# Comparison row and edge weights of a graph network's one-hots held in a PSUM bank

**Profiler page.** How to read it: one execution, slowest core, us unless ns; L and a number is a source line. 1 busy time by engine, 2 the same in 40 slices (tenths; PEclk the granted TensorE clock), 3 DMA queues, 4 the chain that set the end, 5 groups by cost and what they waited for, 6 DMA issues and landing times.

```text
span 11525.5 us, 144036 instructions
## 1 busy us (share of the span) xinstructions
PE 7443.9 (65%) x41494; PEld 6087.0 (53%) x41494; DVE 4772.4 (41%) x10826; ACT 1489.8 (13%) x2477; POOL 8123.8 (70%) x7855
## 2 busy tenths in 40 slices
PE   6777777778888888788888883344444443333334
PEld 3555545557777777677777773333333333333333
DVE  5444444455555555544444555323323340010102
ACT  3111111121111111422222221100000000000000
POOL 0777777757777777477777770677777757777775
PEclk9666666668888888999999996555555555555555
DMA  6111212122222222455555552211111121111112
GB/s 232 55 56 55 56 54 56 55 63 73 76 76 76 76 75 72 135 175 175 177 177 180 174 179 74 63 49 49 49 49 49 49 54 52 52 52 52 52 52 63
DMA packets 676580, 991.42 MB, mean 86 GB/s; under 512 B 276236, under 2 KB 483916, under 8 KB 676270
## 3 DMA queue, kind: packets, MB, share of 16 engines
q0 software_dynamic: 251008, 515.91, 15.3%
q1 hardware_dynamic: 425344, 473.35, 13.9%
q10 hardware_dynamic: 144, 1.32, 0.0%
HBM read 749.61 MB, written 240.34 MB: 86 GB/s over the span
## 4 chain that ended last, share of the span: by engine, by line
POOL 48%; issue 20%; PE 17%; DVE 6%; DMA 5%; DVEq 1%; POOLq 1%; ACT 0%; ACTq 0%; SPq 0%
POOL WORK L593 46%; PE BANK L1629 6%; PE BANK L1485 5%; DMA WORK<-tab,IDX 4%; POOL cells L553 2%; PE BANK L1617 2%; DVE WORK L1254 2%; PE BANK L1607 1%; PE BANK L1599 1%; DVE A L1212 1%; DMA cells<-WORK,IDX 1%; PE BANK L1439 1%; PE BANK L1440 1%; DMA tab<-WORK 1%; DVE WORK L860 0%
## 5 line engine op out<-in xcount | busy, mean ns | idle before, releaser
L593 POOL DMA_INDIRECT WORK<-tab,IDX x6272 | 6400.1, 1020 | 2312.7 <-issue 2207.8
L1485 PE MATMUL BANK<-WORK 128*128 128x80 f32 x9408 | 2130.7, 420 | 2805.4 <-DMA WORK<-tab,IDX 2805.4
L1485 PEld LDWEIGHTS BANK<-WORK 128*128 128x128 f32 x9408 | 2017.3, 325 | 3047.4 <-issue 2379.0
L553 POOL DMA_INDIRECT cells<-WORK,IDX x1568 | 1666.2, 1063 | 546.1 <-issue 472.8
L970 DVE TENSOR_TENSOR A<-A,BANK 128x80 f32 x784 | 185.6, 237 | 2886.9 <-PE BANK L1485 2779.6
L1559 PEld LDWEIGHTS BANK<-WORK 128*128 128x128 f32 x6272 | 841.6, 210 | 490.0 <-DVE WORK L1153 325.4
L1559 PE MATMUL BANK<-WORK 128*128 128x80 f32 x6272 | 842.2, 293 | 244.0 <-DVE WORK L1153 242.6
L1629 PE MATMUL BANK<-A,WORK 128*128 128x129 f32 x4800 | 702.7, 308 | 266.4 <-DVE WORK L1254 266.4
L1629 PEld LDWEIGHTS BANK<-A,WORK 128*128 128x128 f32 x4800 | 665.0, 221 | 283.6 <-DVE WORK L1254 283.6
L1538 PE MATMUL BANK<-B2S,ONES 128*128 128x128 bf16 x3136 | 708.0, 226 | 0.0
L953 DVE TENSOR_TENSOR WORK<-IOB,DREL 128x640 f32<-128x640 bf16 x784 | 637.3, 818 | 31.5 <-issue 26.3
(11 more groups left out here) (211 smaller groups left out, 8906.0 us busy)
## 6 DMA issues: line engine op xcount, KB each, us to landing
A<-cells SPq DMA_DIRECT2D x160, 975.0 KB
WORK<-tab,IDX POOLq DMA_INDIRECT x6272, 2.5
A<-in_rbf SPq DMA_DIRECT2D x196, 512.0 KB
tab<-WORK SPq DMA_DIRECT2D x100, 512.0 KB, 2.6
cells<-WORK SPq DMA_DIRECT2D x50, 780.0 KB, 6.1
A<-drow_d SPq DMA_DIRECT2D x196, 160.0 KB
tab<-WORK SPq DMA_DIRECT2D x100, 256.0 KB, 2.3
cells<-WORK,IDX POOLq DMA_INDIRECT x1568
```

What stands on the lines that cost most here:

```text
L553: pool.indirect_dma_start(cells, bass.IndirectOffsetOnAxis(IDX[:, j // 2, c:c + 1], 0), ring2[:, j, t, :], None).then_inc(rows_out[j], 16)
L593: pool.indirect_dma_start(ring[:, j, t, :], None, tabs[p], bass.IndirectOffsetOnAxis(IDX[:, j // 2, c:c + 1], 0))\
L1485: last = mm(BANK[4 + j % 2][:, 0:W], ring[:, j, t, :], sel[:, j % 2, t, :], start=(t == 0), stop=(t == GT - 1))
```

**Starting point.**

- time, median of three (lowest to highest): 11531.68 us (11530.45 to 11557.65)
- the profiled execution: time, span: 11527.42 us, 11525.5 us
- busy: PE, PEld, DVE, ACT, POOL: 65%, 53%, 41%, 13%, 70%
- chain that ended last: POOL, issue, PE, DVE, DMA: 48%, 20%, 17%, 6%, 5%
- gathers (L593): count, busy, mean, idle before: 6272, 6400.1 us, 1020 ns, 2312.7 us (2207.8 by issue)
- scatters (L553): count, busy, mean, idle before: 1568, 1666.2 us, 1063 ns, 546.1 us (472.8 by issue)
- compare of destinations (L953): count, mean: 784, 818 ns
- POOL in 10200 to 10700 us (pass 4): 379.26 us busy, 397 instructions

**Computes.**

```python
h = relu(layernorm(x)); x = x + L0(h, edge_weight, src, dst, edge_type)       # relational convolution
h = relu(layernorm(x)); x = x + L1(h, edge_vec, edge_length, src, dst)        # MLP of the edge length times gathered rows
h = relu(layernorm(x)); x = x + L2(h, src, dst, rbf)                          # msg = m(rbf) * Wxh[dst], summed by src
h = relu(layernorm(x)); x = x + L3(h, src, dst)                               # two convolutions with degree norms

# in L0, L1, L3: rows of a table are gathered by src and summed by dst, e.g.
msg = table[src] * edge_norm[:, None]
agg = jax.ops.segment_sum(msg, dst, num_segments=N)
# in L2 the sum goes the other way: rows by dst, summed by src (the edges are not sorted by src)
```

**Change tried.** One PSUM bank, 7, is not used by TensorE in passes 0, 3 and 4, and it is cleared of use in pass 2 by having both halves of the cell sums go through bank 6 (after the last part, through banks 6 and 5). The row of numbers is copied there, in fp32 instead of bf16, ahead of passes 0, 3 and 4; in pass 0 VectorE copies the 32 edge weights of each iteration there too; in pass 2 the row of wanted numbers lies there. The compares and the product by the weights read them from the bank. Pass 1 still reads the row in SBUF, as TensorE writes bank 7 there.

```diff
+        iota_p = BANK[7][:, 0:P]
+        ew_p = BANK[7][:, P:P + IT]
+        wanted = BANK[7][:, 0:P]
...
-        wanted = A0[:, 11324:11452]
...
-            def select(p, i, j, g):
+            def select(p, i, j, g, i_all=None):
...
-                eq = v.tensor_tensor(at, IOB[:, 0:W].unsqueeze(1).to_broadcast([P, GT, W]),
+                numbers = IOB if p == 1 else iota_p
+                eq = v.tensor_tensor(at, numbers[:, 0:W].unsqueeze(1).to_broadcast([P, GT, W]),
                                      group_tiles(DREL, i, j).unsqueeze(2).to_broadcast([P, GT, W]), ALU.is_equal)
                 if p == 0:
                     eq.then_inc(s_wsel, 1)
                     v.wait_ge(s_wsel, g + 1)
-                    eq = v.tensor_tensor(at, at, group_tiles(ew_t, i, j).unsqueeze(2).to_broadcast([P, GT, W]), ALU.mult)
+                    v.wait_ge(ew_ok, i_all + 1)
+                    eq = v.tensor_tensor(at, at, ew_p[:, GT * j:GT * j + GT].unsqueeze(2).to_broadcast([P, GT, W]), ALU.mult)
...
-                v.tensor_tensor(oh0[:, j % 2], IOB[:, 0:NB].unsqueeze(1).to_broadcast([P, GT, NB]),
+                v.tensor_tensor(oh0[:, j % 2], iota_p[:, 0:NB].unsqueeze(1).to_broadcast([P, GT, NB]),
...
             def first_pass():
...
+                step(v.tensor_copy(iota_p, IOB[:, :]))
...
                         n = r * ITS + i
+                        v.tensor_copy(ew_p, ew_t[:, ds(IT * i, IT)]).then_inc(ew_ok, 1)
...
             def plain_pass(p):
 
                 deg = DEG[:, 1]
+                step(v.tensor_copy(iota_p, IOB[:, :]))
...
-                                                           IOB[:, 0:wide].unsqueeze(1).to_broadcast([P, GT, wide]),
+                                                           iota_p[:, 0:wide].unsqueeze(1).to_broadcast([P, GT, wide]),
...
-            def add_cells(u, cu, s):
+            def add_cells(u, cu, s, bank=6):
...
-                found = BANK[6 + s][:, 0:(b1 - b0) * (FEAT + 1)].rearrange("p (b f) -> p b f", f=FEAT + 1)
+                found = BANK[bank][:, 0:(b1 - b0) * (FEAT + 1)].rearrange("p (b f) -> p b f", f=FEAT + 1)
...
-                            add_cells(2 * i + k, cu, s)
+                            add_cells(2 * i + k, cu, s, 6 - s)
...
-            def cell_sums(cu, k, s):
+            def cell_sums(cu, k, s, bank=6, adds=2):
 
                 pe.wait_ge(match_ok, 2 * cu + s + 1)
-                pe.wait_ge(cell_add, 2 * cu + s + 1)
+                pe.wait_ge(cell_add, 2 * cu + s + adds)
...
-                    to = BANK[6 + s][:, (b - b0) * (FEAT + 1):(b - b0 + 1) * (FEAT + 1)]
+                    to = BANK[bank][:, (b - b0) * (FEAT + 1):(b - b0 + 1) * (FEAT + 1)]
...
-                            cell_sums(units_done(q, SPANS) + 2 * i + k, k, s)
+                            cell_sums(units_done(q, SPANS) + 2 * i + k, k, s, 6 - s, 1)
```

More of the change, by code:

```diff
@@ L252, in gnn_kernel @@
             sem(n) for n in ("s_dstl", "s_rows16", "s_rows_out", "s_rank", "s_rank_out"))
-        blocks_ok, rank_mm, prod_ok, rank_ok, rt_ok, s_nq = (
-            sem(n) for n in ("blocks_ok", "rank_mm", "prod_ok", "rank_ok", "rt_ok", "s_nq"))
+        ew_ok, blocks_ok, rank_mm, prod_ok, rank_ok, rt_ok, s_nq = (
+            sem(n) for n in ("ew_ok", "blocks_ok", "rank_mm", "prod_ok", "rank_ok", "rt_ok", "s_nq"))
         zero_out = sem("zero_out")
@@ L1020, in first_pass @@
                             blocks_of(i, j, g)
-                            select(0, i, j, g)
+                            select(0, i, j, g, n)
                             if j:
```

**Forecast.** GpSimd issuing indirect DMAs, 1568 per pass, was taken as the bound, losing time to collisions with VectorE. Gains of 250, 155, 195 and 10 us, less 40 and 110, left about 455 us: 11080 us, range 10940 to 11270.

**Effect.** Change in run time: -3.6%.

The kernel with the change takes 11126.62 us (median of four, 11122.45 to 11131.23) against 11539.95 us for the kernel before measured beside it: a ratio of 0.964, with a 95% interval of 0.9624 to 0.9657. The forecast was 11080 us, in a range of 10940 to 11270. The medians differ by 413.3 us: the profiled execution of the kernel before lies 12.5 us under its median, that of the changed kernel 4.0 us over it.

What follows compares the result with a forecast made beforehand.

Steps and rivals of the forecast that it cites:

- The collision and its cure: A gather took 1.55 us beside a VectorE compare with two SBUF inputs, 0.94 us beside a multiply with a PSUM input.
- VectorE's work stays as long: The compares given a PSUM input already run at about one element per ns; VectorE is busy only half the time.
- the way to the other side: PSUM-input compares hold GpSimd up just as much and run 10% longer: about 11590 us; chance of slower 0.04.
- Pass 0 gives 250 us less 40 for the edge preparation left in SBUF: Pass 0 gathers: 0.16 us x 1568 = 250 us won, less 40 us for edge preparation that stays in SBUF.
- Pass 3 gives 155 us, pass 4 10 us: Pass 3 wins 0.10 us x 1568 = 155 us; pass 4, near its floor, about 10 us.
- Pass 2, which scatters, gives 195 us less 110 because TensorE soon sets the pace: Pass 2 scatters: 0.125 us x 1568 = 195 us won, less 110 us because TensorE is already 86% busy.
- The shared bank adds no wait: Shared bank 6 in pass 2 adds no wait: a cell match already follows the previous addition on VectorE.

**Why the prediction was right, and where it was wrong.**

The main cause: GpSimd issues the gathers that pace passes 0 and 3, and here a VectorE instruction with both inputs in SBUF held an indirect DMA issue up, while a comparison or product with one input in a PSUM bank did not. The proof is the kernel with the same fp32 row of numbers and copied edge weights kept in SBUF: 11536.76 us, 0.9995 of the kernel before, against 0.964 with the bank.

- *The collision and its cure.* Right. Beside VectorE instructions with both inputs in SBUF one gather took 3.01 us instead of 0.94; beside the same comparisons and the same product with an input in the bank, gathers took 0.94 us. The page "SBUF — State Buffer" of the Trainium skill, section "Who interferes with whom", says that a VectorE instruction with two SBUF inputs contends with a GpSimd instruction that reads SBUF, and one with at most one SBUF input, outside VectorE's two-port modes, does not. The gather's timing on either side of the change agrees with that (3.01 and 0.94 us); whether it is the reading of its row numbers from SBUF that waits, no run here shows.
- *VectorE's work stays as long.* Right: the destination comparison took 818 ns before and 816 ns after, with fp32 numbers from the bank in place of bf16 numbers from SBUF. So the way to the other side that the prediction named, comparisons that run 10% longer and hold GpSimd up just as much, did not come.
- *Pass 0 gives 250 us less 40 for the edge preparation left in SBUF.* Gave 226.5 us. The 40 us were too many: from 300 to 2200 us of the changed kernel 41 of 1512 gathers still took over 1 us, all of them begun beside instructions of the edge preparation, and all that they lost is 12 us.
- *Pass 3 gives 155 us, pass 4 10 us.* Gave 159.0 and 22.4 us.
- *Pass 2, which scatters, gives 195 us less 110 because TensorE soon sets the pace.* Wrong: it gave nothing (the stage became 11.7 us longer), though scatters fell from 1063 to 980 ns as expected. The terms of the sum add up to 460 us (the text has "about 455"), and the spans differ by 396.8 us: the sum had 97 us too much in pass 2 (85, and the 11.7 by which the stage grew), and 33 us too little in passes 0, 3 and 4. That the total came as near as it did is in part luck, as these misses go opposite ways. The step that failed is the reading that GpSimd set the pace there because the timeline showed it waiting only 0.30 us between issues. In that stretch it was catching up on messages that had been made already: VectorE waited 6.94 us there for scatters to land:

  ```profile
  5713.81 0.17 DVE L1229 TENSOR_SCALAR A<-A 128x16 int32<-128x16 int32 x1 [6.94 <-DMA cells<-WORK,IDX]
  ```

  Over the whole pass GpSimd also waited 70.6 us for messages; it was near the limit (2137 of 2186.4 us) but did not set it. The chain of the pass named the scatters for only 11.7%, and the match, the sums of the cells and the rest of TensorE's turn for most. With the wanted row alone put back in SBUF the kernel took 11135.8 us against 11126.62, and scatters took 1072 ns: no loss that shows.
- *What paces pass 2 instead.* A round between VectorE and TensorE: VectorE makes a match (a comparison of keys), TensorE sums cells with it after its other products, VectorE adds the sum before it makes the next match. With the match cut to a third the kernel took 10927.58 us, 199 us less. VectorE's matches took 214 us less by it, and TensorE's sums 106 us less (716.4 to 610.4): TensorE waited less for the match, and the granted clock was higher in the sums. One sum took 3.91 us at a clock of 0.56 after a wait of 1.63 us, a like one in the kernel with short matches 2.27 us at 1.00 after 0.82 us. With the bias products of pass 2's second layer left out, TensorE was busy 160 us less there, and the kernel became only 58 us shorter. TensorE's being 86% busy was thus not the limit that the prediction took it for; VectorE's match stood in series with it.
- *The shared bank adds no wait.* In the program it adds none: a match already follows the previous addition on VectorE. On the chip it was not tested alone. Pass 2 was 9.9 to 14.1 us longer than before in each of three kernels with the shared bank (2196.3 us with row, weights and wanted row in SBUF, 2200.5 with the wanted row alone there, 2198.1 with all in the bank). Executions of one kernel differ by as much (11530.45 to 11557.65 us before), so a cost of some 10 us is neither shown nor ruled out.

**What to carry to other kernels.**

Where GpSimd's issues pace a stage, look in the timeline for those that are longer than the shortest and see which VectorE instruction was running when they began: if both its inputs lie in SBUF, moving one small, reused operand into a spare PSUM bank took the delay away here at no cost in VectorE's time. Price it by stage as (period now - undisturbed issue - gap) x count, but only after the chain of that stage, over all of it, names GpSimd; a window in which an engine never waits can be one in which it works off a backlog. Where two engines take turns, relieving the one with the higher busy share may return little (58 of 160 us here). Shortening what stands in series in the other may return more (199 us here), but see in the trace what else changed by it, the first engine's granted clock above all.

**What was not expected of the hardware.**

What held a gather was the moment at which it began. In the kernel before, 635 gathers of passes 0, 3 and 4 took over 1 us (in 300 to 2400, 7300 to 9300 and 9600 to 11400 us). Every one of them began while VectorE was running an instruction with both inputs in SBUF, and ended 0.81 to 0.84 us after the end of one. Where such an instruction only began beside a gather that was already under way, 372 times, none of the gathers took over 1 us. The gather of 3.01 us fits this: it began beside the first of three such instructions without a gap, and ended 0.82 us after the end of the third; the fourth, which began 0.12 us after the third, did not hold it. So the loss doesn't follow from VectorE's time alone. In pass 4 before, of 397 gathers in 500 us, beside 50 comparisons, only 13 took over 1 us, and they lost about 5 us together; in pass 0, with three such instructions in each group of eight gathers, the loss was about 0.15 us on every gather (1.408 - 1.253).

An instruction with a single SBUF tensor input can hold GpSimd too. In pass 2, in the changed kernel without the bias product, a scatter beside VectorE's choice of rows (one int16 input, converted to fp32, and one number for each partition) took 1.32 us instead of the median of 0.969 us:

```profile
5540.31 0.74 DVE L1220 TENSOR_SCALAR A<-A,STATE 80x1024 f32<-80x1024 int16 x1
5540.56 1.32 POOL L556 DMA_INDIRECT cells<-WORK,IDX  x1 [0.30 <-issue]
```

In the changed kernel itself 91 of the 1568 scatters took over 1.05 us, and all 91 had this instruction beside them. The Trainium skill's "SBUF — State Buffer", section "Who interferes with whom", names tensor_scalar among the operations that can take the port pair shared with GpSimd, when their operands meet the conditions of VectorE's two-port modes. This row fits it; in which mode the instruction ran isn't in the trace.
